# Stage distances of a software-pipelined attention and feed-forward kernel, and who computes the low halves

**Profile.** The page is one execution under the profiler, slowest core; times in us unless marked ns, Lnnn a source line. Parts: engine busy times, 40 slices in busy tenths (PEclk is TensorE's granted clock), DMA queues, the critical chain, the costliest instruction groups (busy, mean ns, idle before and its releaser), DMA issues.

```text
span 290.2 us, 5999 instructions
## 1 busy us (share of the span) xinstructions
PE 238.3 (82%) x2240; PEld 218.8 (75%) x2240; DVE 193.9 (67%) x389; ACT 151.6 (52%) x297; POOL 146.8 (51%) x207
## 2 busy tenths in 40 slices
PE   7552657786877789989998999899899899798990
PEld 7442536676775779979997999899798798797980
DVE  2453355659969879666896999699888475551605
ACT  4233245547545467666755576656546555345430
POOL 4716557465557758917683867558466223020000
PEclk9966595577879899999999999999999999999997
DMA  6933873161143134105212510341001001010111
GB/s 211 294 100 102 301 207 91 49 165 49 38 128 94 40 90 132 38 21 147 56 40 62 141 56 4 93 129 38 2 2 40 2 2 37 1 38 0 38 36 36
DMA packets 23949, 22.87 MB, mean 79 GB/s; under 512 B 2928, under 2 KB 23664, under 8 KB 23920
## 3 DMA queue, kind: packets, MB, share of 16 engines
q1 hardware_dynamic: 23104, 22.29, 26.1%
q10 hardware_dynamic: 816, 0.20, 0.3%
HBM read 7.60 MB, written 2.10 MB: 33 GB/s over the span
## 4 chain that ended last, share of the span: by engine, by line
PE 69%; DVE 18%; issue 4%; POOL 4%; ACT 2%; DMA 2%; DVEq 0%; POOLq 0%; ACTq 0%
PE p_y L807 19%; PE p_mm L742 6%; PE p_g L742 5%; PE p_mm L744 5%; PE p_mm L743 5%; PE p_s L876 5%; PE p_g L743 5%; PE p_g L744 5%; DVE row_max L642 4%; DVE qk_rest L672 4%; PE p_st L771 3%; PE p_t L751 3%; PE p_o L901 2%; PE p_o L903 2%; PE p_t L845 1%
## 5 line engine op out<-in xcount | busy, mean ns | idle before, releaser
L642 DVE TENSOR_REDUCE row_max<-p_s 128x4 f32<-128x512 f32 x64 | 43.8, 684 | 39.3 <-PE p_s L876 39.2
L807 PE MATMUL p_y<-w_proj_raw,h_act 128*128 128x256 f32 x256 | 61.3, 383 | 0.0
L807 PEld LDWEIGHTS p_y<-w_proj_raw,h_act 128*128 128x128 f32 x256 | 46.3, 190 | 5.1
L456 ACT ACTIVATE prob<-p_st 128x512 f32<-128x512 f32 x64 | 38.0, 593 | 13.4 <-PE p_st L771 11.2
L742 PE MATMUL p_g<-x_hi,w_fc_hi 128*128 128x256 f32 x128 | 39.3, 307 | 1.4 <-DVE x_lo L697 1.4
L876 PE MATMUL p_s<-K,Q 96*128 96x128 bf16 x256 | 28.3, 239 | 14.6 <-DVE row_max L642 8.6
L377 POOL TENSOR_TENSOR prob<-prob 128x512 f16<-128x512 f32 x27 | 32.8, 1218 | 10.0 <-ACT prob L456 10.0
L743 PE MATMUL p_g<-x_lo,w_fc_hi 128*128 128x256 f32 x128 | 36.1, 282 | 0.0
L744 PE MATMUL p_g<-x_hi,w_fc_lo 128*128 128x256 f32 x128 | 36.1, 282 | 0.0
L703 DVE TENSOR_TENSOR prob<-prob 128x512 f16<-128x512 f32 x37 | 36.0, 972 | 0.0
L876 PEld LDWEIGHTS p_s<-K,Q 96*128 96x128 bf16 x256 | 17.7, 106 | 19.7 <-DVE row_max L642 8.8
(11 more groups left out here) (95 smaller groups left out, 594.1 us busy)
## 6 DMA issues: line engine op xcount, KB each, us to landing
K<-parts SPq DMA_DIRECT2D x48, 128.0 KB, 2.4
Q<-parts SPq DMA_DIRECT2D x48, 128.0 KB, 2.4
ctx_raw<-ctx_t SPq DMA_DIRECT2D x8, 256.0 KB, 2.5
out<-X SPq DMA_DIRECT2D x8, 256.0 KB, 2.1
X<-x SPq DMA_DIRECT2D x1, 1024.0 KB, 8.9
w_fc_raw<-wfc_t SPq DMA_DIRECT2D x1, 1024.0 KB, 5.3
w_proj_raw<-wproj_t SPq DMA_DIRECT2D x1, 1024.0 KB, 7.7
X<-x SPq DMA_DIRECT2D x1, 768.0 KB, 6.0
```

The costliest lines, as they stand in the source:

```text
L456: nc.scalar.activation(prob[:, i % PB, :], p_st[:, :], ACT.Exp, scale=SCALE).then_inc(exp_done, 1)
L642: nc.vector.tensor_reduce(row_max[:, n % 3, HQ * q:HQ * (q + 1)], p_s[:, :, :], AX.X, ALU.max).then_inc(max_done, 1)
L807: last = nc.tensor.matmul(p_y[:, k, :], h_act[:, buf, j, toks], W_raw["proj"][:, 2 * i + j, :], start=2 * i + j == 0 and k == 0, stop=2 * ...
```

**Old kernel.**

| | before |
|---|---|
| median of 3 runs | 290.73 us |
| profiled execution: its own time, its span | 292.05 us, 290.2 us |
| TensorE matmul busy | 238.3 us, 82% |
| DVE busy | 193.9 us, 67% |
| ScalarE busy | 151.6 us, 52% |
| GpSimd busy | 146.8 us, 51% |
| mean granted TensorE clock | 0.905 |
| chain that ended last | PE 69%, DVE 18%, issue 4%, GpSimd 4% |

**Reference program.**

```python
x = x + xattn(layernorm(x), ctx, ctx, ...)   # x, ctx: 16 batches x 128 tokens x 256, 16 heads of 16
x = x + ffn(layernorm(x), W_fc, W_proj)

# xattn: Q = x@w_q.T + b_q; K, V likewise from ctx
scores = einsum('bhsd,bhtd->bhst', Q, K) / sqrt(16)
out = einsum('bhst,bhtd->bhsd', softmax(scores), V) @ w_o.T + b_o

# ffn
h = square(relu(x @ W_fc.T))                 # 256 -> 1024
y = h @ W_proj.T                             # 1024 -> 256
# five steps from mem = 0; the result is the share of steps with a spike
reset = mem > 1; mem = 0.9 * mem + y - reset; spk = mem > 1
```

**Change tried.** The constants that place stages in the loop over quarters are changed. The first scores and maxima move from 9 and 8 to 8 and 7 quarters ahead of the transposed scores, the output product from 9 to 8 behind them, and the second normalisation, its transposes and the feed-forward part by 2 to 4 quarters. The first product `T_G[0]` thus stands 26 quarters behind the first scores in place of 29. The first normalisation moves from -18 to -20 and its transposes from -16 to -18; the statistics and deviations of the last batches move from -13 and -12 to -14 and -13. Of the low halves DVE took three of four up to quarter 20 and two of four afterwards; it now takes two of four throughout, and GpSimd the others.

```diff
-    T_S1, T_MAX, T_MSPLIT, T_MT = -9, -8, -4, -3
-    T_ST, T_PLO, T_PV, T_OEV, T_OT, T_OP = 0, 1, 2, 6, 7, 9
-
-    T_NORM1, T_CTX, T_XT = -18, -17, -16
+    T_S1, T_MAX, T_MSPLIT, T_MT = -8, -7, -4, -3
+    T_ST, T_PLO, T_PV, T_OEV, T_OT, T_OP = 0, 1, 2, 6, 7, 8
+
+    T_NORM1, T_CTX, T_XT = -20, -17, -18
     T_QK = [-13, -14]
     T_V, T_XB = -10, -1
-    T_DEV2, T_NORM2, T_XT2 = 15, 17, 18
-    T_G = [20, 22, 24, 26]
-    T_H = [23, 25, 26, 29]
-    T_Y, T_LIF, T_FIN = 29, [31, 32, 33, 35, 37], 38
-
-
-    T_STATS1, T_DEV1, T_ONES, T_WO = -13, -12, -6, -2
+    T_DEV2, T_NORM2, T_XT2 = 13, 14, 16
+    T_G = [18, 20, 22, 24]
+    T_H = [21, 23, 25, 27]
+    T_Y, T_LIF, T_FIN = 27, [29, 30, 31, 32, 33], 34
+
+
+    T_STATS1, T_DEV1, T_ONES, T_WO = -14, -13, -6, -2
     T_FC = 4
 
-    PLO_DVE, PLO_DVE_EARLY, EARLY = (0, 2), (0, 1, 2), 20
+    PLO_DVE = (0, 2)
 
     def plo_on_dve(i):
 
-        return i % NQ in (PLO_DVE_EARLY if i < EARLY else PLO_DVE)
+        return i % NQ in PLO_DVE
```

**Predicted.** DVE and waits bound the kernel before the feed-forward work joins, TensorE from about 110 us. Gains 3.5 + 1.5 + 1 + 1.2 + 0.5 = 7.7 us of 290.7 gave 283; forecast 283.5 us, range 278.5 to 288.5.

**Effect.** Slower: a run takes 0.66% more time than it did.

The changed kernel took 293.38 us in the median of 20 runs (289.83 to 295.48), the kernel before 291.19 us in 20 runs of the same session. The ratio is 1.0066, with a 95% interval of 1.0035 to 1.0096: slower by 0.7%, about 2 us.

What follows compares the result with a forecast made beforehand.

Steps and rivals of the forecast that it cites:

- the strongest way to the other side: In-order engines wait for each other inside a quarter: 0.2 us in each of 64 quarters, 13 us, giving 296; slower 0.08.
- The head: Before the first scores: earlier statistics and deviations let GpSimd start Q's third part near 23, not 27.21; 3.5 us gained.
- The low halves: First 20 quarters: DVE gives five to GpSimd, about 4.9 us of DVE time, but is only partly on the chain; 1.5 us.
- The feed-forward distances: TensorE fills idle time sooner, 1 us; previous group's `p_y` fills tail wait, 1.2 us; heavy products spread more evenly, 0.5 us.

**Why the prediction failed.**

The prediction was 283.5 us (278.5 to 288.5), with 0.84 for faster. Measured were 293.38 us against 291.19 us before, slower by 0.7% (ratio 1.0066, interval 1.0035 to 1.0096).

**The main cause of the outcome.** It is the shorter distance between the row maxima, which DVE takes, and their split on GpSimd. With the maxima 7 quarters ahead in place of 8, the last maximum of a batch and its split fall in the same quarter. GpSimd spends 69.2 us waiting for it in place of 33.9, and holds up what stands behind the split. With only the first scores and maxima put back to 9 and 8 quarters, the kernel took 286.74 us against 291.59 us before, ratio 0.9848, and that wait fell to 32.6 us. The scores and the maxima were always moved together, so that it is the maxima's place that counts is read from the waits. The largest path that was isolated runs from GpSimd's late residue of V (what is left of V after its first part) to ScalarE's copy of V and the exponential behind it. With only that residue moved ahead of the split, the kernel took 290.29 us against 292.03 us before, ratio 0.9922, and ScalarE's wait for it fell from 13.3 to 0.8 us. That is 1.4 of 2.2 points; the trace places this gain almost wholly ahead of the first output of the feed-forward part. How the other 0.7 are lost stays open. Moving the split itself one quarter later, into the quarter of the transposes that read it, gave 293.27 us against 292.03, ratio 1.003, hardly a gain.

**The step that failed** is the price of tighter distances. The prediction named such waits inside a quarter, "GpSimd for the row maximum" among them, as the strongest way to the other side and gave it 13 us, but put only 0.08 on slower. The sum had no term for it. It could have been had from the constants: -7 + 3 = -4 is the quarter of the split, and the split stands first in GpSimd's program. An engine that is busy half of its time was counted as one with room. The runs showed in its place that its waiting is not free, since TensorE and ScalarE wait for what it does next: the two constants of the first scores and maxima cost 6.7 us (286.74 us with them put back, 293.44 us with only the statistics put back, which changes nothing, on the same chip).

**The head, predicted -3.5 us: nothing.** Statistics and deviations one quarter earlier were to free Q's third part sooner. The deviations did come 4 us earlier, and Q's third part was ready 2.5 us earlier, but they now held up K's third part as well, and SyncE issues K's transfers before Q's six, which leave about 0.64 us apart (3.82 us for six). The first scores start at 30.53 us against 30.71 before, and with the statistics put back the kernel took 293.44 us, ratio 1.007, like the changed kernel. The prediction saw that K's part would be delayed, but did not follow it into the queue behind it.

**The low halves, predicted -1.5 us: no gain.** Five of them were moved from DVE to GpSimd in the early quarters. With them put back the kernel took 292.36 us, ratio 1.0017, if anything better. DVE was in fact relieved: from the first to the 21st exponential it was busy for 43.3 us in the changed kernel and for 46.5 us with the low halves put back. But the stretch took 61.2 against 61.9 us in these two executions, so DVE's time was not what it waited for; GpSimd had 38.1 us of work there in place of 32.7. Over the whole execution DVE's busy time even rose by 1.6 us against the kernel before, since five other groups of its instructions ran 7.6 us longer together. Two of them are shown in the last section; the low halves are not what lengthened them.

**The feed-forward distances, predicted -1 - 1.2 - 0.5 = -2.7 us: right in kind.** The gap of 1.41 us in front of the last group's first product is closed. With the whole feed-forward part and the output product put back the kernel took 295.36 us and the ratio rose to 1.0123, which values them at about 1.7 us, with overlapping intervals. ScalarE's wait for the residue of V also grew there, from 13.3 to 22.2 us, so even these 1.7 us are not theirs for certain.

The gains were real as a whole, about 4.4 us (ratio 0.9848 without the shorter score distance) where 7.7 were counted. The parts put back one at a time do not add up to these 4.4 us: nothing for the statistics, nothing for the low halves, at most 1.7 us for the feed-forward part. They were put back in the kernel that already suffered from the score distance, which can hide a part's value, and the first normalisation and its transposes, two quarters earlier in every run here, were never put back. Where the rest comes from is open.

**What to carry to other kernels.**

When a distance in a software pipeline is shortened, list for each wait in which step its producer now runs. If it is the same step as the consumer's, look at what stands behind the consumer on that in-order engine, not at how busy the engine is. Change distances one at a time or in pairs: here one bad distance hid a gain of 1.5%. Measure each part's value in a kernel without the bad one. Where a distance must stay short, put the waiting step behind those that other engines are waiting for.

**What the runs showed of the hardware.**

Some DVE instructions took more than twice as long when a GpSimd instruction was running as they began. The clearest case is the multiplication of the attention output by `inv_sum`, with both inputs in SBUF; the addition of `p_o`, of the same size with one input in PSUM, is unchanged. From the costliest groups by shape, of the kernel before:

```profile
L692 DVE TENSOR_TENSOR att<-att,p_o 128x256 f32<-128x256 f32 x16 | 6.7, 418 | 0.4
...
L718 DVE TENSOR_TENSOR att<-att,inv_sum 128x256 f32<-128x256 f32 x16 | 6.5, 406 | 0.0
```

and of the changed kernel:

```profile
L718 DVE TENSOR_TENSOR att<-att,inv_sum 128x256 f32<-128x256 f32 x16 | 9.8, 614 | 2.0 <-DVE att L692 0.5
...
L692 DVE TENSOR_TENSOR att<-att,p_o 128x256 f32<-128x256 f32 x16 | 6.7, 417 | 0.4
```

The mean went from 406 to 614 ns, that of the addition stayed at 417. The mean hides two kinds: ten of the 16 multiplications of the changed kernel took 424 to 428 ns, six took 840 to 1124. Each of the six began 0.2 to 0.5 us after a low half on GpSimd, and ended 0.27 to 0.29 us after that low half had. At 142.67 us one took 0.85 us while GpSimd's low half ran from 142.20 to 143.25. In the kernel before no low half ran beside one of them, and all 16 took 404 to 408 ns. The Trainium skill, page "SBUF — State Buffer", section "SBUF: two separate sides", says that a DVE instruction with two SBUF inputs and a GpSimd instruction that reads SBUF exclude each other for a whole instruction. The rows above agree with it.

It is where GpSimd's work falls in time, more than how much of it there is, that sets this price: with the low halves back on DVE early the mean was still 640 ns, and with the first scores and maxima put back 568. So neither the low halves nor the score distance brought this price about; some other part of the change did. Two other instructions do follow the score distance. The first threshold count (`spikes<-y_in`, one input, in SBUF) took 413 ns in the mean before, 570 in the changed kernel and 412 with the scores put back; the sum of `spikes` and `X`, with both inputs in SBUF, took 686, 837 and 685.

Not every change of a duration comes from GpSimd. The addition of `p_mm`, which lies in PSUM, to `X` went from 362 to 425 ns. It took 426 ns at 240.57 us of the changed kernel too, where nothing ran on GpSimd. There it stood behind a wait for TensorE all 16 times, before only once; whether that is the reason was not tested.
